# Type rows in two PSUM banks in turn, an edge-count table built 4 nodes at a time, and found weights added one group later: a change to the first graph layer of a GNN kernel

## The chip, the cores and the metric

The kernel runs on one core of a Trainium2 chip. The core has a TensorE (PE in the rows; PEld are its weight loads), a VectorE (DVE), a ScalarE (ACT), a GpSimd (POOL) and a SyncE (SP), each with an instruction stream of its own, and they meet only at semaphores. PSUM, the memory that TensorE writes, has banks of 512 fp32 columns. The metric is device microseconds (us) from start to end of one execution.

## The reference

Only what the change touches is shown. There are 3125 nodes with 256 features and 50000 edges, sorted by destination, and each edge has one of 4 types. Two networks run one after the other. The second has four layers, and each layer is

```
h   = einsum('ni,rio->rno', X, W)             # 4 products per node, one per type
msg = h[etype, src] * inv_deg[:, None]        # inv_deg = 1 / max(count[dst, etype], 1)
agg = segment_sum(msg, dst)
out = agg + X @ root + bias
X   = elu(layer_norm(out) * gamma + beta) + X
```

`inv_deg` is the same in all four layers. The destinations are far from evenly spread (dst = 3125 u^2): the first 128 nodes receive 10299 edges, nodes 1024 to 1151 receive 1683.

## The kernel before

**Tiles, columns and groups.** Nodes are cut into 25 tiles of 128. Edges are cut into 391 columns of 128, and four columns (J) make a group. GpSimd gathers the product rows of the 128 edges of a column from HBM into a ring (line 452, one instruction per column); SyncE counts what has landed (line 340). VectorE writes for each column a 128x128 matrix S that has the edge's weight at (edge, node), and TensorE adds S times the gathered rows to the sum of the tile (`four`, line 670). A column at the border of two tiles is visited in both, so layer 0 has 123 groups: 21 in tile 0, then 9, 7, 6, 6, 5, 5, 5 in tiles 1 to 7, 4 in tiles 8 to 13, 15 and 18, and 3 in the others.

**Layer 0 (`first_layer` on TensorE, the loop under line 1461 on VectorE).** Here the weights aren't known yet. For each group, TensorE's `select` (line 679) forms by one 512-column matmul the type rows of the group's four columns: for every edge the inverse counts of all 128 nodes for that edge's type. VectorE's `find` (line 1389, four instructions per group, one per column) compares the edge's destination with the node numbers, multiplies by the type row, writes S, and leaves the weight it found in `found`; an addition (line 1395) puts four found weights into `inv_c`, which the later layers use. In the middle of a tile all groups use the same four S buffers, so a find waits for the matmul that last read its buffer (`agg_mm`).

On TensorE the order in a tile is: root product (line 659), select of the second group, four matmuls of the first, then per further group the select of the next group and the four matmuls of this one; at the end the select of the next tile's first group, the transpose and the products of the tile before the last one (`messages`, line 598). On VectorE it is: finds of all groups, selector, then the layer norm of the tile before (lines 1257 to 1445).

**The edge-count table.** For nodes 0 to 127, layers 1 to 3 use a table of counts per (source tile, node, type) in place of gathers. It is built in layer 0, in parts called windows. A window covers WD nodes. Each column of 128 edges that touches its nodes is a visit: VectorE makes a one-hot key (line 1316) and a one-hot source (line 1318), TensorE multiplies the two into PSUM (line 634), and ScalarE copies the finished window out (line 812). `WINDOWS` says which windows follow which tile: window t follows tile t, for tiles 0 to 15. Both engines begin a window with three values read from a table into registers (`window_visits`, line 264) and a loop of variable length. On VectorE the window stands behind the layer norm, on TensorE behind the messages.

Of the kernel before, what the change touches and what calls it, by code (L numbers as in the profile page):

```python
# [8 lines left out]
ALU = mybir.AluOpType  # L9
ACT = mybir.ActivationFunctionType  # L10
AX = mybir.AxisListType

P = 128
N = 3125
D = 256
E = 50000
L = 4
R = 4
NT = -(-N // P)
NP = NT * P  # L20
J = 4
# [7 lines left out]
DT = 1  # L29
DN = DT * P  # L30
WD = 8
NW = DN // WD
TRC = NT * R
WQ = 2
VB = 2
WINDOWS = tuple(range(17))
# [38 lines left out]
def program(nc, x, src, dst, etype, eweight, weights, roots, biases, gammas, betas, out):  # L75
# [11 lines left out]
    with ctx:  # L87
# [149 lines left out]
        dense = pw[:, 1, 0:DT * D]  # L237
        half_win = WD * TRC // 2
# [223 lines left out]
        def _(pe):  # L462
# [5 lines left out]
            pe.sem_inc(s["S_ready"], 1)  # L468
# [153 lines left out]
            def edge_pairs(w):  # L622
# [4 lines left out]
                for k in range(2):  # L627
                    nc.tensor.matmul(pw[:, k, 0:half_win], zeros[:, 0:P], zeros[:, 0:1].to_broadcast([P, half_win]), start=True, stop=True)
                with pe.Fori(first, end) as c:
                    n = c + off  # L630
                    pe.wait_ge(s["hot_edges"], n + 1)
                    pe.sem_inc(s["passed"], 1)
                    for k in range(2):
                        m = nc.tensor.matmul(pw[:, k, 0:half_win], hot_src[:, bass.ds(n % VB, 1), :].rearrange("p b n -> p (b n)"),  # L634
                                             hot_key[:, bass.ds(n % VB, 1), k * half_win:(k + 1) * half_win].rearrange("p b n -> p (b n)"),
                                             start=False, stop=True, skip_group_check=True)
                    m.then_inc(s["visit_mm"], 1)
                nc.tensor.matmul(pw[:, 1, 0:1], zeros[:, 0:P], zeros[:, 0:1], start=False, stop=True, skip_group_check=True).then_inc(s["win_mm"], 1)
# [26 lines left out]
            def four(t, c, at, v, landed_at):  # L665

                for j in range(J):
                    pe.wait_ge(s["S_ready"], v + (j + 2))
# [5 lines left out]
            def select(t, c, v):  # L674
# [4 lines left out]
                nc.tensor.matmul(rowb[:], typ_rows[:, bass.ds(c * ROW, P)], inv_sel[:, t % 2, :, :].rearrange("p j n -> p (j n)"),  # L679
# [102 lines left out]
        def _(act):  # L782
# [21 lines left out]
            def window_out(w):  # L804
# [5 lines left out]
                for k in range(2):  # L810
                    d = at + k * WD // 2
                    m = nc.scalar.activation(stage[:, :, d:d + WD // 2, :].rearrange("p t d r -> p d t r"),
                                             pw[:, k, 0:half_win].rearrange("p (d t r) -> p d t r", d=WD // 2, r=R), ACT.Copy)
                m.then_inc(s["win_out"], 1)
# [153 lines left out]
        def _(dve):  # L968
# [411 lines left out]
            def find(t, c, w, at, back):  # L1380
# [176 lines left out]
```

## Time and profile before

| what | us |
|---|---|
| median of 3 runs (2398.38 to 2409.26) | 2408.01 |
| the profiled execution, its own time | 2411.19 |
| its span, first to last instruction | 2409.5 |
| layer 0 with its gathers, about 320 to 1030 us of the span | 710 |
| layers 1 and 2, each | 450 |
| layer 3 with the last norm | 480 |

The profiled execution lies 3.2 us above the median of the runs. Times in the rows count from the first instruction. Mean granted TensorE clock of the span: 0.874 of full speed.

### The profile page before, as it was taken

Reading aid. Unit: us, or ns where it says so; the run is one execution under the profiler, and the core shown is the slowest. Engines: PE = TensorE matmul, PEld = TensorE weight load, DVE = VectorE, ACT = ScalarE, POOL = GpSimd, SP = SyncE. Lnnn points to the kernel's source line nnn. Section 1 sums busy time; section 2 is a strip of 40 time slices with the busy share of each in tenths; the row PEclk is TensorE's granted clock in tenths of the full one; section 3 lists DMA queues with packets and bytes.
Section 4 is the critical chain, followed back from the end, with each engine's and each line's share of the span. In section 5 each row is a group of like instructions: output and inputs, shape, how many; then the busy total and the mean of one; then the engine's idle time right before and its main releaser. Section 6 shows DMA issues by size and latency. Waiting matters only on the chain.

```text
span 2409.5 us, 41670 instructions
## 1 busy us (share of the span) xinstructions
PE 1875.5 (78%) x6754; PEld 1228.8 (51%) x6755; DVE 1334.3 (55%) x4858; ACT 237.9 (10%) x480; POOL 1396.2 (58%) x1511
## 2 busy tenths in 40 slices
PE   3479967777787788868889996788999947778764
PEld 2245544333444445535667663456775625567543
DVE  6683363454555556614456673345566615467776
ACT  2003200000011111100001111000111200000000
POOL 4300047665554546267777774777777567777772
PEclk9589969688888989967899998789999969898888
DMA  5002243233333333445556554455654454455332
GB/s 155 0 1 96 96 140 102 85 105 110 108 104 101 117 101 118 119 155 161 169 182 230 158 154 127 152 171 175 221 189 149 132 195 152 150 177 192 112 118 58
DMA packets 143833, 321.47 MB, mean 133 GB/s; under 512 B 55401, under 2 KB 66779, under 8 KB 143378
## 3 DMA queue, kind: packets, MB, share of 16 engines
q0 software_dynamic: 65664, 179.39, 26.1%
q10 hardware_dynamic: 67046, 128.78, 14.8%
q1 hardware_dynamic: 10972, 11.51, 1.6%
q8 instruction: 66, 1.08, 0.2%
q14 instruction: 85, 0.70, 0.1%
HBM read 253.64 MB, written 65.94 MB: 133 GB/s over the span
## 4 chain that ended last, share of the span: by engine, by line
PE 46%; issue 14%; DVE 14%; POOL 10%; DMA 7%; DVEq 5%; POOLq 1%; ACT 1%; ACTq 0%; SPq 0%
PE acc L670 21%; PE hp L598 11%; POOL space L452 9%; DMA space<-h_rows,idx_now 7%; PE acc L659 3%; PE pw L696 3%; PE pw L634 3%; DVEq L264 2%; PE rowb L679 2%; PE acc L619 2%; DVE S L1389 2%; DVE S L1285 1%; DVE small L1234 1%; DVE S L1402 1%; DVE small L1238 1%
## 5 line engine op out<-in xcount | busy, mean ns | idle before, releaser
L452 POOL DMA_INDIRECT space<-h_rows,idx_now x1368 | 1330.3, 972 | 612.2 <-issue 390.9
L670 PE MATMUL acc<-space,S 128*128 x3432 | 953.8, 425 | 193.1 <-SPq L340 154.6
L670 PEld LDWEIGHTS acc<-space,S 128*128 128x128 f32 x3432 | 674.0, 209 | 418.8 <-issue 321.0
L1402 DVE TENSOR_SCALAR S<-iota,ecol 128x128 f32<-128x128 f32 x1224 | 378.2, 366 | 520.3 <-PE acc L670 409.5
L598 PE MATMUL hp<-held,XT 128*128 128x512 f32 (+1 forms) x800 | 372.5, 609 | 4.7 <-ACT XT L789 4.7
L1389 DVE SCALAR_TENSOR_TENSOR S<-iota,ecol,rowb 128x128 f32<-128x128 f32 x492 | 153.7, 347 | 180.8 <-PE acc L670 164.3
L598 PEld LDWEIGHTS hp<-held,XT 128*128 128x128 f32 x800 | 154.4, 197 | 161.7 <-issue 154.6
L428 POOL COPY idx_now<-idx 128x20 int32 x76 | 19.6, 258 | 298.1 <-DMA h_rows<-hst 297.8
L659 PE MATMUL acc<-held,XT 128*128 128x256 f32 (+1 forms) x388 | 127.5, 460 | 53.9 <-issue 53.9
L800 ACT ACTIVATE hst<-hp 128x512 f32<-128x512 f32 x200 | 119.4, 597 | 482.9 <-PE hp L598 477.6
L659 PEld LDWEIGHTS acc<-held,XT 128*128 128x128 f32 x388 | 83.3, 226 | 101.6 <-issue 92.3
L634 PE MATMUL pw<-space,work 128*128 x192 | 72.9, 478 | 64.1 <-DVE work L1318 55.9
L889 ACT ACTIVATE work<-work 128x256 f32<-128x256 f32 x100 | 41.7, 417 | 819.7 <-DVE work L1441 817.8
L679 PE MATMUL rowb<-inv_sel,held 128*128 128x512 bf16 x123 | 51.8, 422 | 90.1 <-DVE S L1389 71.2
L1285 DVE TENSOR_TENSOR S<-inv_sel,work 128x400 bf16<-128x400 bf16 x196 | 65.8, 392 | 87.2 <-PE acc L619 86.7
L1316 DVE TENSOR_SCALAR space<-space,ecol 128x800 f16 x96 | 45.0, 469 | 77.1 <-issue 45.1
L789 ACT ACTIVATE XT<-tr 128x256 f32<-128x256 f32 x100 | 38.4, 384 | 485.5 <-PE tr L587 475.7
L696 PE MATMUL pw<-space 128*128 128x256 f32 x312 | 81.8, 407 | 0.0
L679 PEld LDWEIGHTS rowb<-inv_sel,held 128*128 x123 | 12.0, 98 | 130.7 <-issue 129.1
L696 PEld LDWEIGHTS pw<-space 128*128 128x128 f32 x312 | 77.3, 327 | 2.4
L634 PEld LDWEIGHTS pw<-space,work 128*128 x192 | 19.5, 102 | 114.4 <-issue 111.7
L696 PE MATMUL pw<-inv_rows,space 128*128 128x256 f32 x288 | 73.4, 398 | 0.0
(329 smaller groups left out, 1330.4 us busy)
## 6 DMA issues: line engine op xcount, KB each, us to landing
h_rows<-hst ACTq DMA_DIRECT2D x100, 512.0 KB, 3.2
space<-h_rows,idx_now POOLq DMA_INDIRECT x1368, 2.8
space<-h_rows ACTq DMA_DIRECT2D x39, 512.0 KB, 4.3
space<-adj_rows ACTq DMA_DIRECT2D x75, 256.0 KB, 4.8
inv_rows<-h_rows ACTq DMA_DIRECT2D x36, 512.0 KB
adj_rows<-space ACTq DMA_DIRECT2D x8, 800.0 KB
x_rows<-X ACTq DMA_DIRECT2D x1, 3200.0 KB, 10.2
held<-x_rows ACTq DMA_DIRECT2D x1, 3200.0 KB, 13.1
```

Of the source, the lines that this page charges most:

```text
L264: return eng.value_load(tab[0:1, bass.ds(col, 1)], min_val=lo, max_val=hi)
L452: pool.indirect_dma_start(ring[:, k, :], None, h_gather, bass.IndirectOffsetOnAxis(ap=idx_now[:, k:k + 1], axis=0)).then_inc(landed[k], 16)
L598: m = nc.tensor.matmul(hp[b][:], XT[:, k, columns_of(t)], rhs, start=k == 0, stop=k == KH - 1)
L634: m = nc.tensor.matmul(pw[:, k, 0:half_win], hot_src[:, bass.ds(n % VB, 1), :].rearrange("p b n -> p (b n)"), hot_key[:, bass.ds(n % VB, 1 ...
L659: nc.tensor.matmul(accs[t % 2][:, 0:D], XT[:, k, columns_of(t)], wts[:, bass.ds(l, 1), k, R * D:NB].rearrange("p a c -> p (a c)"), start=k ...
L670: nc.tensor.matmul(accs[t % 2][:, 0:D], S[:, at * J + j, :], ring[:, bass.ds((c + j) % SLOTS, 1), :].rearrange("p a d -> p (a d)"), start= ...
L679: nc.tensor.matmul(rowb[:], typ_rows[:, bass.ds(c * ROW, P)], inv_sel[:, t % 2, :, :].rearrange("p j n -> p (j n)"), start=True, stop=True ...
L696: m = nc.tensor.matmul(dense, of[:, :, r], h_back[t % 2][:, r * D:(r + 1) * D], start=False, stop=True, skip_group_check=True)
L800: nc.scalar.activation(hst[:, half, b * 512:(b + 1) * 512], hp[b][:], ACT.Copy).then_inc(s["h_out"], 1)
L1285: return v.tensor_tensor(out_ap, iota_j[:, 0:n, :], place[:, g, c, :].unsqueeze(1).to_broadcast([P, n, J]), ALU.is_equal)
L1389: v.scalar_tensor_tensor(out=S[:, at * J + j, :], in0=iota[:, t * P:(t + 1) * P], scalar=dst_c[:, bass.ds(c + j, 1)], in1=rowb[:, j * P:(j ...
L1402: v.tensor_scalar(S[:, at * J + j, :], iota[:, t * P:(t + 1) * P], dst_c[:, bass.ds(c + j, 1)], inv_c[:, bass.ds(c + j, 1)], ALU.is_equal, ...
```

## The change

Three things change, all in layer 0.

1. The PSUM tensor `pw` (two banks) and the bank `rowb` trade places. `select` writes the type rows into one half of `pw` and then the other (`v & J` picks it), and waits only for the finds of the group before the last one. `S_ready` starts J higher for that.
2. A window covers 4 nodes instead of 8, so it fits one bank, `rowb`, with one matmul per visit instead of two. There are 32 windows instead of 16, and four instead of two one-hot buffers (`VB`). Windows 0 to 7 follow tiles 0 to 7, one each; windows 8 to 31 follow tiles 8 to 19, two each.
3. The found weights of a group are added (`add_found`) between the second and third find of the next group, instead of behind the fourth find of their own.

```diff
-WD = 8
+WD = 4
...
-WQ = 2
-VB = 2
-WINDOWS = tuple(range(17))
+WQ = 4
+VB = 4
+WINDOWS = (*range(9), *range(10, 33, 2))
...
-        dense = pw[:, 1, 0:DT * D]
-        half_win = WD * TRC // 2
+        dense = rowb[:, 0:DT * D]
+        window = rowb[:, 0:WD * TRC]
+        type_rows = pw[:].rearrange("p k n -> p (k n)")
...
-            pe.sem_inc(s["S_ready"], 1)
+            pe.sem_inc(s["S_ready"], 1 + J)
...
-                for k in range(2):
-                    nc.tensor.matmul(pw[:, k, 0:half_win], zeros[:, 0:P], zeros[:, 0:1].to_broadcast([P, half_win]), start=True, stop=True)
+                nc.tensor.matmul(window, zeros[:, 0:P], zeros[:, 0:1].to_broadcast([P, WD * TRC]), start=True, stop=True)
...
-                    for k in range(2):
-                        m = nc.tensor.matmul(pw[:, k, 0:half_win], hot_src[:, bass.ds(n % VB, 1), :].rearrange("p b n -> p (b n)"),
-                                             hot_key[:, bass.ds(n % VB, 1), k * half_win:(k + 1) * half_win].rearrange("p b n -> p (b n)"),
-                                             start=False, stop=True, skip_group_check=True)
-                    m.then_inc(s["visit_mm"], 1)
+                    nc.tensor.matmul(window, hot_src[:, bass.ds(n % VB, 1), :].rearrange("p b n -> p (b n)"),
+                                     hot_key[:, bass.ds(n % VB, 1), :].rearrange("p b n -> p (b n)"),
+                                     start=False, stop=True, skip_group_check=True).then_inc(s["visit_mm"], 1)
...
-                    pe.wait_ge(s["S_ready"], v + (j + 2))
+                    pe.wait_ge(s["S_ready"], v + (J + j + 2))
...
-                nc.tensor.matmul(rowb[:], typ_rows[:, bass.ds(c * ROW, P)], inv_sel[:, t % 2, :, :].rearrange("p j n -> p (j n)"),
+                nc.tensor.matmul(type_rows[:, bass.ds((v & J) * P, J * P)], typ_rows[:, bass.ds(c * ROW, P)], inv_sel[:, t % 2, :, :].rearrange("p j n -> p (j n)"),
                                  start=True, stop=True).then_inc(s["t_sel"], J)
...
+            def add_found(c, w):
+
+                dve.wait_ge(s["S_ready"], w + (2 * J + 1))
+                dve.wait_ge(s["inv_add"], w + (J + 1))
+                dve.sem_inc(s["passed"], 1)
+                v.tensor_tensor(inv_c[:, bass.ds(c, J)], inv_c[:, bass.ds(c, J)], found[:, bass.ds(w % (2 * J), J)], ALU.add).then_inc(s["inv_add"], J)
+
-            def find(t, c, w, at, back):
+            def find(t, c, w, at, back, earlier=None):
...
-                                           in1=rowb[:, j * P:(j + 1) * P], op0=ALU.is_equal, op1=ALU.mult,
+                                           in1=type_rows[:, bass.ds((w & J) * P + j * P, P)], op0=ALU.is_equal, op1=ALU.mult,
                                            accum_out=found[:, bass.ds(w % (2 * J) + j, 1)]).then_inc(s["S_ready"], 1)
-                dve.wait_ge(s["S_ready"], w + (J + 1))
-                dve.wait_ge(s["inv_add"], w + (J + 1))
-                dve.sem_inc(s["passed"], 1)
-                v.tensor_tensor(inv_c[:, bass.ds(c, J)], inv_c[:, bass.ds(c, J)], found[:, bass.ds(w % (2 * J), J)], ALU.add).then_inc(s["inv_add"], J)
+                    if j == 1 and earlier:
+                        add_found(*earlier)
```

Line numbers in the rows of the changed kernel are a few lower or higher than in the kernel before. On VectorE the loop over the middle groups of tile 0 stood so before (ISA and REGISTER_ALU are register work of the engine's sequencer, some of it with a wait; lines 1384 to 1389 are the find, 1392 and 1395 the addition):

```order
L1386 REGISTER_ALU [waits agg_mm]
L1387 REGISTER_ALU [waits inv_add]
L1389 ISA [waits t_sel]
L1389 SCALAR_TENSOR_TENSOR S,found<-iota,ecol,rowb 128x128
L1384 REGISTER_ALU
L1389 ISA [waits agg_mm]
L1389 SCALAR_TENSOR_TENSOR S,found<-iota,ecol,rowb 128x128
...
L1392 REGISTER_ALU
L1395 ISA [waits S_ready,inv_add]
L1395 TENSOR_TENSOR ecol<-ecol,found 128x4
```

The same loop now, up to the third find (lines 1386 to 1391 are the find, 1377 and 1380 the addition):

```order
L1391 ISA [waits t_sel]
L1391 REGISTER_ALU
L1391 ISA
L1391 SCALAR_TENSOR_TENSOR S,found<-iota,ecol,pw 128x128
L1386 REGISTER_ALU
L1391 ISA [waits agg_mm]
L1391 ISA
L1391 SCALAR_TENSOR_TENSOR S,found<-iota,ecol,pw 128x128
L1377 REGISTER_ALU
L1380 ISA [waits S_ready,inv_add]
L1380 REGISTER_ALU
L1380 TENSOR_TENSOR ecol<-ecol,found 128x4
```

The addition moved between the second and third find, and every find has one more register instruction ahead of it, since the half of `pw` is picked at run time.

On VectorE, behind the layer norm of tile 8 (line 1445 is its last instruction), the two windows now follow one another, each with its three table values (line 265), here up to the second window's first key:

```order
L1445 SCALAR_TENSOR_TENSOR X<-work 128x256 [waits n_exp,n_elu]
...
L1307 ISA
L1311 ISA [waits visit_mm]
...
L1311 TENSOR_SCALAR space<-space,ecol 128x400
...
L1313 TENSOR_SCALAR work<-space,work 128x128
...
L1307 COMPARE_AND_BRANCH
L265 TENSOR_LOAD tab
L265 ISA x2
...
L1307 UNCONDITIONAL_BRANCH
...
L1311 ISA [waits visit_mm]
...
L1311 TENSOR_SCALAR space<-space,ecol 128x400
```

Before there was one such loop behind the layer norms of tiles 0 to 15 and none behind those of tiles 16 to 24. The keys are 400 instead of 800 wide.

On TensorE, at the same place, the second window begins with its own three table values and waits for ScalarE's copy of the first (`win_out`):

```order
L633 ISA [waits hot_edges]
...
L633 MATMUL rowb<-space,work 128x400
...
L629 COMPARE_AND_BRANCH
L636 MATMUL rowb<-zeros 128x1
L265 TENSOR_LOAD tab
L265 ISA x2
...
L628 MATMUL rowb<-zeros 128x400 [waits win_out]
L629 UNCONDITIONAL_BRANCH
```

A visit has one matmul of line 633 where it had two of line 634, and the wait for the copy comes right behind the window that is copied instead of one tile later.

## Rows read from the trace of the kernel before

**Rows 1.** Busy us of each engine in layer 0: PE, PEld, DVE, ACT, POOL, clock.

```profile
320.00:1030.00 710.00, 541.67 (x1831) 307.67 (x1830) 386.03 (x1779) 63.50 (x132) 387.13 (x417) 0.85 0.37 108
```

**Rows 2.** Who waited for whom, 400 to 1030 us: total, times, longest.

```profile
DVE S L1389 <- PE acc L670: 144.7, 86, 3.5
...
PE rowb L679 <- DVE S L1389: 60.1, 59, 2.4
PE pw L634 <- DVE work L1318: 55.9, 67, 4.1
```

**Rows 3.** Timeline, TensorE: root products that open tiles 1, 6, 8, 16, 20.

```profile
467.00 2.06 PE L659 MATMUL acc<-held,XT 128*128 128x256 f32 x4
...
647.24 2.06 PE L659 MATMUL acc<-held,XT 128*128 128x256 f32 x4
...
704.35 2.06 PE L659 MATMUL acc<-held,XT 128*128 128x256 f32 x4
...
891.36 2.06 PE L659 MATMUL acc<-held,XT 128*128 128x256 f32 x4
...
950.82 1.03 PE L659 MATMUL acc<-held,XT 128*128 128x256 f32 x4
```

**Rows 4.** Timeline, one round between two groups of tile 6.

```profile
654.20 1.99 PE L670 MATMUL acc<-space,S 128*128 x8
...
656.37 0.35 DVE L1389 SCALAR_TENSOR_TENSOR S<-iota,ecol,rowb 128x128 f32<-128x128 f32 x1
...
657.04 0.39 PE L679 MATMUL rowb<-inv_sel,held 128*128 128x512 bf16 x1 [0.85 <-DVE S L1389]
...
657.41 1.99 PE L670 MATMUL acc<-space,S 128*128 x8
```

**Rows 5.** Timeline, VectorE: layer norm, five visits and next tile's first find.

```profile
662.58 0.43 DVE L1257 BATCH_NORM_STATS2 st<-acc 128x6 f32<-128x256 f32 x1
...
669.39 0.48 DVE L1316 TENSOR_SCALAR space<-space,ecol 128x800 f16 x1 [2.06 <-issue]
...
670.40 0.43 DVE L1316 TENSOR_SCALAR space<-space,ecol 128x800 f16 x1 [0.38 <-issue]
...
674.96 0.35 DVE L1389 SCALAR_TENSOR_TENSOR S<-iota,ecol,rowb 128x128 f32<-128x128 f32 x1 [0.42 <-issue]
```

**Rows 6.** The columns of rows 1, for the window of tile 0 (20 visits).

```profile
441.00:467.00 26.00, 17.29 (x43) 4.45 (x44) 14.59 (x44) 0.00 (x0) 16.97 (x18) 0.53 0.34 96
```

**Rows 7.** Timeline, VectorE: tile 16, which has no window behind it.

```profile
905.38 0.35 DVE L1389 SCALAR_TENSOR_TENSOR S<-iota,ecol,rowb 128x128 f32<-128x128 f32 x1 [0.18 <-issue]
...
910.32 0.35 DVE L1389 SCALAR_TENSOR_TENSOR S<-iota,ecol,rowb 128x128 f32<-128x128 f32 x1 [3.25 <-PE acc L670]
...
914.19 0.43 DVE L1257 BATCH_NORM_STATS2 st<-acc 128x6 f32<-128x256 f32 x1
```

**Rows 8.** Register work by line: ns min/median/max, first and last start.

```profile
L264 DVEq TENSOR_LOAD <-tab x417: 296/303/1100, 65.0 to 2392.0; - x139
L264 DVEq FUSED_REGOPS  x417: 183/190/211, 65.4 to 2392.4; - x139
...
L1389 DVEq FUSED_REGOPS  x492: 93/93/146, 355.1 to 1011.2; - x164
```

**Rows 9.** Timeline, GpSimd: gathers of columns 24 and 83, all between them follow closely.

```profile
359.65 0.95 POOL L452 DMA_INDIRECT space<-h_rows,idx_now  x1 [6.16 <-PE acc L670]
...
437.14 0.97 POOL L452 DMA_INDIRECT space<-h_rows,idx_now  x1 [0.30 <-PE acc L670]
```

**Rows 10.** Window operations by line: ns min/median/max, first and last start.

```profile
L1316 DVE TENSOR_SCALAR space<-space,ecol x96: 427/428/633, 440.4 to 889.4; 128x800 f16 x96
...
L1318 DVE TENSOR_SCALAR work<-space,work x96: 235/249/473, 440.8 to 889.8; 128x128 f16 x96
...
L812 ACT ACTIVATE space<-pw x32: 497/501/505, 467.2 to 892.0; 128x400 f32<-128x400 f32 x32
```

**Rows 11.** The columns of rows 2, tiles 6 to 24 (645 to 1030 us).

```profile
PE rowb L679 <- DVE S L1389: 34.5, 30, 2.4
```

More of the change, by code:

```diff
@@ L632, in edge_pairs @@
                     pe.sem_inc(s["passed"], 1)
-                    for k in range(2):
-                        m = nc.tensor.matmul(pw[:, k, 0:half_win], hot_src[:, bass.ds(n % VB, 1), :].rearrange("p b n -> p (b n)"),
-                                             hot_key[:, bass.ds(n % VB, 1), k * half_win:(k + 1) * half_win].rearrange("p b n -> p (b n)"),
-                                             start=False, stop=True, skip_group_check=True)
-                    m.then_inc(s["visit_mm"], 1)
-                nc.tensor.matmul(pw[:, 1, 0:1], zeros[:, 0:P], zeros[:, 0:1], start=False, stop=True, skip_group_check=True).then_inc(s["win_mm"], 1)
+                    nc.tensor.matmul(window, hot_src[:, bass.ds(n % VB, 1), :].rearrange("p b n -> p (b n)"),
+                                     hot_key[:, bass.ds(n % VB, 1), :].rearrange("p b n -> p (b n)"),
+                                     start=False, stop=True, skip_group_check=True).then_inc(s["visit_mm"], 1)
+                nc.tensor.matmul(window[:, 0:1], zeros[:, 0:P], zeros[:, 0:1], start=False, stop=True, skip_group_check=True).then_inc(s["win_mm"], 1)
             pe.wait_ge(s["y_ready"], NT)
@@ L809, in window_out @@
                 act.wait_ge(s["win_mm"], w + 1)
[L810 to L814, printed above, removed]
+                nc.scalar.activation(stage[:, :, at:at + WD, :].rearrange("p t d r -> p d t r"),
+                                     window.rearrange("p (d t r) -> p d t r", d=WD, r=R), ACT.Copy).then_inc(s["win_out"], 1)
                 if w % WQ == WQ - 1:
@@ L1461, in _ @@
                 with dve.Fori(lo_t + J, last_t, J) as c:
-                    find(t, c, w_t + c, 1 - t % 2, 1)
+                    find(t, c, w_t + c, 1 - t % 2, 1, (c - J, w_t + c - J))
                 if t + 1 < NT:
                     selector(t + 1)
-                find(t, last_t, w_t + last_t, t % 2, 0)
+                find(t, last_t, w_t + last_t, t % 2, 0, (last_t - J, w_t + last_t - J))
+                add_found(last_t, w_t + last_t)
                 if t > 0:
```

## Prediction

> **What bounds the kernel now.** I read the stretches first. Layers 1 to 3 keep their code, so only the 710 us of layer 0 can move; TensorE is busy for 542 of them, GpSimd for 387, VectorE for 386 [rows 1]. No engine is full, so I read the chain of waits next. From 400 us on VectorE waits 144.7 us for the matmuls that still read its S buffers, and TensorE waits 60.1 us, in 59 pieces, for the finds that must be done before a select may overwrite the one bank of type rows, and 55.9 us for the one-hots of windows [rows 2]. The two engines pass the work to and fro, and the timeline shows what each hand-over costs.
>
> Tile 0 is another matter. Columns 24 to 83 are gathered one behind the other from 359.65 to 437.14 [rows 9], 1.31 us each, and the finds of tile 0 keep up easily. Tiles 1 to 24 are paced by three pieces of the VectorE/TensorE chain:
>
> - *A round between two middle groups* takes 3.21 us (654.20 to 657.41); TensorE needs 0.39 + 1.99 = 2.38 of it, and stands for the rest because its select waits for the last find [rows 4].
> - *Layer norm and window.* From the start of a norm (662.58) to the first visit is 6.81 us, 2.06 of them an opening in which only the three table values are read; then five visits and the next tile's first find come 5.57 later, so a visit is worth 1.1 us [rows 5]. The window of tile 0 takes 26 us for 20 visits [rows 6]; its first matmuls lie inside that, so I take 1.22 per visit, at a granted clock of 0.53, near 1.2 GHz.
> - *A tile without a window* has 3.25 us of waiting in the finds, for matmuls that stand behind messages, and then goes on into its norm [rows 7].
>
> **The change part by part.** I count visits from the edges, since a visit is a column that touches a window's nodes. Before there are 96: 20 behind tile 0, 35 behind tiles 1 to 5, 10 behind tiles 6 and 7, 31 behind tiles 8 to 15. After there are 112: 15, 26 behind tiles 1 to 5, 7 behind 6 and 7, 46 behind 8 to 15, and 18 behind 16 to 19, which had none.
>
> *Type rows in two banks.* Select now waits for finds that are one group older, so a middle round can fall from 3.21 to TensorE's own 2.38: 0.83 saved. I count it n-3 times in a tile of n groups, since the first finds wait for VectorE's own table loads and the last select already has its finds. That is 18 rounds in tiles 1 to 5, 4 in tiles 6 and 7, 7 in tiles 8 to 15, 1 in tiles 16 to 19, none later.
>
> *A register instruction more per find, and the addition.* Register work of a find takes 0.093 us [rows 8]. In the first and last group of a tile nothing hides it: eight times, 0.8 us, and the addition inside the last find is on the path too; against this the additions that stood behind other finds leave it. I book 0.45 per tile net, between 0 and 1.0. Tile 0 hides it behind its gathers.
>
> *Narrower visits.* A key of 800 takes 0.428 us, the 128-wide one-hot 0.249 [rows 10]. That is 0.27 ns per column, so 400 columns fewer save 0.107 us. Four one-hot buffers also take away most of the wait for a matmul two visits back. I book 0.92 per visit instead of 1.1, between 0.85 (the two operations and a little register work) and 1.0 (only the key shorter). In tile 0, where one matmul of 400 replaces two, I book 0.8: it is the clocked-down TensorE that sets the pace there.
>
> *A second window behind a tile.* It begins with three loads of 0.30 and 0.19 [rows 8], 1.5 us, and gaps as in the 2.06 opening. I book 1.9, bounds 1.3 (loads run ahead of the visits' end) and 3.1 (TensorE begins its own loads only after its last visit, and waits for the copy of 0.50 [rows 10]). I take 1.9 because the copy and TensorE's loads run while VectorE does its own three loads. Tiles 16 to 19 get two openings, and I book 3.6 per pair: 1.7, a little under the 2.06 of [rows 5], and 1.9.
>
> *The clock.* The root product takes 2.06 behind a window and 1.03 where there was none [rows 3], so tiles 16 to 19 also lose about 1.0 in all.
>
> *Booked at nothing.* The additions between finds lie under the wait for S buffers. The table's DMAs move the same bytes. ScalarE's copy is half as long and as hidden as before where a tile has one window; without that cover it costs 0.50 per window.
>
> The sum, in us:
>
> - tiles 0 to 5: visits 20 x 1.22 + 35 x 1.1 = 62.9 become 15 x 0.8 + 26 x 0.92 = 35.9, -27.0; rounds 18 x 0.83 - 5 x 0.45 = 12.7 saved; together -39.7
> - tiles 6 and 7: visits 11.0 become 6.4, -4.6; rounds -(4 x 0.83 - 0.9) = -2.4; together -7.0
> - tiles 8 to 15: visits 34.1 become 42.3, +8.2; eight second openings +15.2; rounds -(7 x 0.83 - 3.6) = -2.2; together +21.2
> - tiles 16 to 19: visits 16.6, openings 14.4, rounds 1.8 - 0.83 = +1.0, clock +1.0; together +33.0
> - tiles 20 to 24: 5 x 0.45 = +2.3
>
> That is +9.8. The gathers allow the first line: the last column of tile 1, 32 columns behind column 83, starts at 437.14 + 32 x 1.31 = 479 and needs about 3 more to land, while TensorE would want it at some 476 (467.00 [rows 3] less the 12.4 that the window of tile 0 loses, and nine rounds of 2.4); the 5 to 6 us are partly hidden, since VectorE's norm of tile 0 runs in that time. The profiled execution takes 2411.2, so 2421.0 after; it lies 3.2 above the median of the runs, which gives 2417.8, and I say **2418**, 0.4% above before. Fewer than 12 us (0.5%) a measurement of this kernel can hardly tell from no change.
>
> **The rivals.**
>
> *The forecast case, chance 0.44*: gains early, losses late, 2404 to 2430.
>
> *TensorE never waits for finds again, chance 0.24.* All 60.1 us go, not the 24.9 that I book for 30 rounds. In tiles 6 to 24 the wait is 34.5 us [rows 11], where I book 12 x 0.83 - 19 x 0.45 = 1.4; that is 33.1 more. In the early tiles the gathers leave room for some 6.5 more. The sum becomes 9.8 - 39.6 = -29.8, so 2378; if half of it comes true, 2398. I give it 2386 (2378 to 2398). For it: the wait stands in every tile. Against it: a wait for the finds of a tile's first group comes from VectorE's late start, and then becomes a wait of the matmuls for S. The Trainium skill says this in "Perfetto Trace Analysis", Matmuls: independent matmul groups should rotate through different PSUM banks, so that one's evacuation overlaps the next group's matmuls. By that rule alone the type rows gain all of this, and the windows, which now share one bank where a window had two, lose some; rows 4 agree with the first half, and no row here shows two windows in a row.
>
> *The second window is bound by TensorE's serial start (slower), chance 0.18.* From the last visit TensorE must do three loads, wait for ScalarE's copy, clear the bank and only then begin; VectorE gets four visits ahead and then waits. Its price is the upper bound of 3.1 for an opening, 1.2 more for each of 12 pairs, +14: 2432. It decides (slower than 0.5%) from about 0.3 us per pair on. For it: TensorE waits for one-hots 55.9 us [rows 2], so it starts late anyway. Against it: this wait shows that TensorE is the earlier of the two at a window.
>
> *The gathers hold tiles 1 to 5 (slower), chance 0.12.* If GpSimd, which must wait for ring space that TensorE frees, can't keep its 1.31 per column while TensorE is faster, the first line of the sum gives only some 24 of its 39.7, and the total is +25: 2433. For it: the last column of tile 1 lands 5 to 6 us late by the reckoning above. Against it: from tile 6 on columns are few for the time of a tile.
>
> **How the numbers follow.** The forecast is the likeliest case. The range reaches from the middle of the first rival to a little above the two slower ones, 2390 to 2437. Faster by over 0.5% means below 2396, slower above 2420. The first rival brings 0.20 to faster and 0.04 to no change. The forecast case lies close under the upper bound, with 0.03 below, 0.28 between and 0.13 above. The two slower rivals bring 0.26 to slower and 0.04 to no change, and 0.02 stays for a gain that I don't see. Together: faster 0.25, same 0.36, slower 0.39.
>
> **What would show it.** In the changed profile a middle round of tile 6 is 2.4, and the wait of select for finds is almost gone from the chain of waits; if it still stands there, the first edit does nothing. A visit period is 0.92, and an opening of a second window about 1.9 from the first one's end. The root products [rows 3] come at about 607 for tile 6 (647.24 before), 658 for tile 8 (704.35), 866 for tile 16 (891.36) and 958 for tile 20 (950.82). A tile 6 before 600 would show that the gathers gave more room than I think, one after 615 that they hold it; tile 20 well before 945 would say that openings or rounds are cheaper, after 970 that TensorE's serial start binds. A slower layer 1 would be a mistake of another kind, since nothing there is moved.

## The result

The changed kernel is slower: 2450.7 us (median of 4) against 2407.0 (median of 4), a ratio of 1.0189 (95% interval 1.0164 to 1.0215). The prediction was 2418 with a range of 2390 to 2437, so the time lies above the range.

Layer 0 takes the whole difference. The first row below is the window table of the changed kernel over layer 0 (us from start to end, length, then busy us and instruction counts of PE, PEld, DVE, ACT and POOL, then the clock, the DMA share and GB/s), the others are its root products that open tiles 1, 6, 8, 16 and 20.

```profile
320.00:1075.00 755.00, 540.76 (x1743) 303.56 (x1774) 398.40 (x1814) 61.00 (x132) 386.52 (x418) 0.82 0.35 103
```

```profile
458.92 2.06 PE L657 MATMUL acc<-held,XT 128*128 128x256 f32 x4
...
620.93 2.06 PE L657 MATMUL acc<-held,XT 128*128 128x256 f32 x4
...
673.91 2.06 PE L657 MATMUL acc<-held,XT 128*128 128x256 f32 x4
...
892.39 2.06 PE L657 MATMUL acc<-held,XT 128*128 128x256 f32 x4
...
990.20 2.06 PE L657 MATMUL acc<-held,XT 128*128 128x256 f32 x4
```

No engine does much more work than before: TensorE is busy for 541 us in both, VectorE for 398 after 386 [rows 1]. The stretch is longer by time in which both of them stand idle. Set against [rows 3], the root products give the account by stage; the column "predicted" holds the prediction's five lines.

| up to the root product of | predicted, us | measured, us | how |
|---|---|---|---|
| tile 6 | -39.7 | -26.3 | 620.93 - 647.24 |
| tiles 6 to 8 | -7.0 | -4.1 | 52.98 - 57.11 |
| tiles 8 to 16 | +21.2 | +31.5 | 218.48 - 187.01 |
| tiles 16 to 20 | +33.0 | +38.4 | 97.81 - 59.46 |
| tiles 20 to 24 | +2.3 (five tiles) | +2.4 | from tile 20 to tile 24 |

The pattern, gains early and losses late, is the one forecast; the gains are too small and the losses too large. The waits of the changed kernel from 400 to 1050 us (total us, times, longest) stand against [rows 2]:

```profile
DVE S L1391 <- PE acc L668: 117.0, 81, 4.0
...
PE rowb L633 <- DVE work L1313: 99.6, 82, 5.7
...
DVE S L1391 <- issue: 37.4, 86, 3.1
...
PE pw L677 <- DVE S L1391: 17.3, 30, 2.1
...
PE acc L668 <- DVE S L1391: 13.1, 15, 2.2
PE acc L668 <- SPq L341: 13.0, 23, 1.3
```

TensorE's wait of select for finds fell from 60.1 to 17.3 us, as the change intended, but its wait for one-hots rose from 55.9 to 99.6, and "issue" (waiting for nothing that the view names) now stands ahead of VectorE's finds for 37.4 us, after 9.4. A wait of TensorE's group of four for finds is new, 13.1 us; the third find of a group now stands behind an addition. The next rows show why. Timeline of the changed kernel in tile 2, first TensorE and then VectorE, over one middle round:

```profile
506.37 0.39 PE L677 MATMUL pw<-inv_sel,held 128*128 128x512 bf16 x1 [0.41 <-DVE S L1391]
506.74 2.00 PE L668 MATMUL acc<-space,S 128*128 x8
509.09 0.39 PE L677 MATMUL pw<-inv_sel,held 128*128 128x512 bf16 x1 [0.35 <-DVE S L1391]
```

```profile
508.38 0.35 DVE L1391 SCALAR_TENSOR_TENSOR S<-iota,ecol,pw 128x128 f32<-128x128 f32 x1 [0.74 <-PE acc L668]
...
508.77 0.35 DVE L1391 SCALAR_TENSOR_TENSOR S<-iota,ecol,pw 128x128 f32<-128x128 f32 x1
...
509.31 0.16 DVE L1380 TENSOR_TENSOR ecol<-ecol,found  x1 [0.18 <-issue]
509.66 0.35 DVE L1391 SCALAR_TENSOR_TENSOR S<-iota,ecol,pw 128x128 f32<-128x128 f32 x1 [0.19 <-issue]
...
510.04 0.35 DVE L1391 SCALAR_TENSOR_TENSOR S<-iota,ecol,pw 128x128 f32<-128x128 f32 x1
...
511.13 0.35 DVE L1391 SCALAR_TENSOR_TENSOR S<-iota,ecol,pw 128x128 f32<-128x128 f32 x1 [0.73 <-PE acc L668]
```

A round is 2.72 us on TensorE and 2.75 on VectorE (508.38 to 511.13), and VectorE stands 0.73 ahead of the next first find. The label says that it waits for a matmul. The chain that ended last (the work that ended last, followed back to what released it), taken for such a round alone, says otherwise. Its line on shares, for 506.3 to 509.3 of the changed kernel, and below it for 528 to 531.5, three visits of a window:

```profile
by line: issue 36.3%; DVE S L1391 24.2%; DVEq L1391 21.9%; DVEq L1380 7.0%; DVEq L1461 3.9%; DVE ecol L1380 2.2%; DVEq L1379 1.7%; DVEq L1388 1.3%; DVEq L1389 1.3%; DVEq L1390 0.7%
```

```profile
by line: issue 45.5%; DVEq L1311 17.7%; DVE work L1313 16.3%; DVE space L1311 13.2%; DVEq L1307 9.1%; DVEq L1313 4.9%; DVEq L1310 1.8%
```

DVEq is the register work of VectorE's sequencer. No row of TensorE is in either chain: in these two stretches VectorE follows its own list of instructions without a break. The same holds for the rounds of tile 3 (537 to 548, 2.1% TensorE), but not for all tiles. In tile 6, where the prediction put its sign, the selects of the changed kernel come 3.26, 3.05 and 2.82 apart, and TensorE's matmuls hold most of the chain (its line for 625.9 to 635):

```profile
625.90 0.38 PE L677 MATMUL pw<-inv_sel,held 128*128 128x512 bf16 x1
...
629.16 0.39 PE L677 MATMUL pw<-inv_sel,held 128*128 128x512 bf16 x1 [0.33 <-DVE S L1391]
...
632.21 0.39 PE L677 MATMUL pw<-inv_sel,held 128*128 128x512 bf16 x1 [0.35 <-DVE S L1391]
...
635.03 0.39 PE L677 MATMUL pw<-inv_sel,held 128*128 128x512 bf16 x1 [0.20 <-DVE S L1391]
```

```profile
by line: PE acc L668 58.6%; issue 13.7%; PE pw L677 10.9%; DVE S L1391 8.9%; DVEq L1391 6.2%; DVEq L1461 0.7%; DVEq L1388 0.6%; DVEq L1379 0.5%; DVE inv_sel L1372 0.5%; DVEq L1390 0.2%
```

In the kernel before, the same line for 654 to 660.7 (rounds of tile 6), and below it for 669.3 to 675 (the window of [rows 5]), read:

```profile
by line: PE acc L670 59.6%; PE rowb L679 17.6%; issue 17.4%; DVE S L1389 5.7%; DVEq L1389 2.8%; DVEq L1388 0.3%
```

```profile
by line: PE pw L634 53.4%; issue 37.4%; DVE work L1318 4.3%; DVE space L1316 2.0%; DVEq L1312 1.7%; DVEq L1316 1.0%; DVEq L1318 0.8%
```

So in these stretches TensorE's matmuls held rounds and visits before the change; VectorE's list is what came up behind them.

A further view of the changed kernel: VectorE behind the norm of tile 7, with two windows (three visits, then four) of which the first key of each and the last key of the first are shown.

```profile
693.82 0.32 DVE L1311 TENSOR_SCALAR space<-space,ecol 128x400 f16 x1 [2.08 <-issue]
...
694.87 0.32 DVE L1311 TENSOR_SCALAR space<-space,ecol 128x400 f16 x1 [0.44 <-issue]
...
695.90 0.32 DVE L1311 TENSOR_SCALAR space<-space,ecol 128x400 f16 x1 [0.53 <-issue]
...
698.75 0.32 DVE L1311 TENSOR_SCALAR space<-space,ecol 128x400 f16 x1 [2.35 <-issue]
...
699.78 0.32 DVE L1311 TENSOR_SCALAR space<-space,ecol 128x400 f16 x1 [0.53 <-issue]
```

A key is 0.32 instead of 0.43, and visits still follow at 1.03 (694.87 to 695.90, 698.75 to 699.78). The second opening costs 2.85 - 1.03 = 1.82; the wait ahead of its first key, 2.35 here, is 2.15 to 2.78 in the twelve pairs.

The last rows are the last group of tile 6 in the changed kernel, from its first find to the norm, and its first find in the kernel before, where the norm started at 662.58 [rows 5]:

```profile
634.36 0.35 DVE L1391 SCALAR_TENSOR_TENSOR S<-iota,ecol,pw 128x128 f32<-128x128 f32 x1
...
636.49 0.43 DVE L1252 BATCH_NORM_STATS2 st<-acc 128x6 f32<-128x256 f32 x1
```

```profile
661.03 0.34 DVE L1389 SCALAR_TENSOR_TENSOR S<-iota,ecol,rowb 128x128 f32<-128x128 f32 x1
```

It takes 2.13 where it took 1.55, and nearly the same two numbers stand in most tiles.

### The profile page after: what moved, and what is told of

It reads as the page before. It is cut to its first block, busy times and chain, and to the rows that moved or that the text cites. A ratio compares the mean times of both kernels' runs of the same rounds, so it can differ in the third digit from the quotient of the medians.

```text
span 2448.1 us, 43047 instructions
## 1 busy us (share of the span) xinstructions
PE 1875.4 (77%) x6658; PEld 1228.1 (50%) x6691; DVE 1345.4 (55%) x4890; ACT 235.4 (10%) x480; POOL 1390.9 (57%) x1511
## 4 chain that ended last, share of the span: by engine, by line
PE 41%; issue 15%; DVE 14%; POOL 10%; DVEq 8%; DMA 7%; POOLq 1%; ACT 1%; ACTq 0%; SPq 0%; another core or an unknown queue 0%
PE acc L668 20%; PE hp L599 10%; POOL space L453 9%; DMA space<-h_rows,idx_now 7%; PE acc L657 3%; DVEq L265 3%; PE rowb L694 3%; DVE S L1391 2%; PE acc L620 2%; DVEq L1391 1%; DVE S L1280 1%; DVE small L1229 1%; DVE small L1233 1%; POOLq L265 1%; DVE work L1438 1%
## 5 line engine op out<-in xcount | busy, mean ns | idle before, releaser
L668 PE MATMUL acc<-space,S 128*128 x3432 | 969.5, 429 | 217.8 <-SPq L341 166.8
L1391 DVE SCALAR_TENSOR_TENSOR S<-iota,ecol,pw 128x128 f32<-128x128 f32 x492 | 168.3, 347 | 187.5 <-PE acc L668 135.0
L633 PE MATMUL rowb<-space,work 128*128 x112 | 53.8, 480 | 110.1 <-DVE work L1313 99.6
L1311 DVE TENSOR_SCALAR space<-space,ecol 128x400 f16 x112 | 37.7, 336 | 112.1 <-issue 97.5
L633 PEld LDWEIGHTS rowb<-space,work 128*128 x112 | 11.5, 103 | 157.2 <-issue 157.2
L694 PE MATMUL rowb<-space 128*128 128x256 f32 x312 | 82.7, 411 | 0.0
L694 PEld LDWEIGHTS rowb<-space 128*128 128x128 f32 x312 | 78.0, 327 | 3.0
L694 PE MATMUL rowb<-inv_rows,space 128*128 128x256 f32 x288 | 73.4, 398 | 0.0
L1229 DVE SCALAR_TENSOR_TENSOR small<-small 128x1 f32<-128x1 f32 x300 | 66.4, 221 | 10.6
L694 PEld LDWEIGHTS rowb<-inv_rows,space 128*128 128x128 f32 x288 | 71.0, 331 | 0.1
```

Source lines behind the costliest of these rows:

```text
L633: nc.tensor.matmul(window, hot_src[:, bass.ds(n % VB, 1), :].rearrange("p b n -> p (b n)"), hot_key[:, bass.ds(n % VB, 1), :].rearrange("p ...
L668: nc.tensor.matmul(accs[t % 2][:, 0:D], S[:, at * J + j, :], ring[:, bass.ds((c + j) % SLOTS, 1), :].rearrange("p a d -> p (a d)"), start= ...
L694: m = nc.tensor.matmul(dense, of[:, :, r], h_back[t % 2][:, r * D:(r + 1) * D], start=False, stop=True, skip_group_check=True)
L1229: v.scalar_tensor_tensor(out=rsv[k][:], in0=rs[k][:], scalar=rs[k][:], in1=vhalf[:], op0=ALU.mult, op1=ALU.mult).then_inc(sem, 1)
L1391: v.scalar_tensor_tensor(out=S[:, at * J + j, :], in0=iota[:, t * P:(t + 1) * P], scalar=dst_c[:, bass.ds(c + j, 1)], in1=type_rows[:, bas ...
```

## The experiments

Theory A, formed from these chains: VectorE's own stream of instructions (register work, branches, table values) sets the pace of visits, of openings and, in the changed kernel, of middle rounds. Theory B, the rival: widths of operands and hand-overs between the engines set it, as the prediction had it. For the visits of the kernel before, the chain above already speaks for B. All ratios are against the kernel before, with 95% intervals; the changed kernel's is 1.0189 (1.0164 to 1.0215).

**The parts by themselves.** Three kernels take the change apart, since the second part alone makes room for the first.

```diff
 # one_bank: the changed kernel without its first part
-            pe.sem_inc(s["S_ready"], 1 + J)
+            pe.sem_inc(s["S_ready"], 1)
...
-                nc.tensor.matmul(type_rows[:, bass.ds((v & J) * P, J * P)], typ_rows[:, bass.ds(c * ROW, P)], inv_sel[:, t % 2, :, :].rearrange("p j n -> p (j n)"),
+                nc.tensor.matmul(type_rows[:, 0:J * P], typ_rows[:, bass.ds(c * ROW, P)], inv_sel[:, t % 2, :, :].rearrange("p j n -> p (j n)"),
...
-                                           in1=type_rows[:, bass.ds((w & J) * P + j * P, P)], op0=ALU.is_equal, op1=ALU.mult,
+                                           in1=type_rows[:, j * P:(j + 1) * P], op0=ALU.is_equal, op1=ALU.mult,
```

> The changed kernel with its first part undone: type rows in one bank, at a fixed place, so each find has one register instruction less. Theory A (VectorE's own instruction stream sets the pace of finds and visits): a middle round goes back from 2.75 to about 3.2, 0.46 x 30 = +14; the eight finds of the first and last group of 24 tiles lose 0.1 each, -19; together 2446 (2438 to 2456), hardly another time than 2450.7. Theory B (the hand-over between TensorE and VectorE sets the pace, and the second bank gains what was booked for it): the rounds come back in full and registers cost nothing, 2468 or more.

```diff
 # add_own: the changed kernel without its third part
-                    if j == 1 and earlier:
-                        add_found(*earlier)
+                add_found(c, w)
...
```

> The changed kernel with its third part undone: each addition stands behind the fourth find of its own group again. Theory A: the stream of instructions is as long as before, but each addition now waits for the find just ahead of it, some 0.3 per group where VectorE is the bound (middle rounds 2.75 to about 3.0): 2458 (2452 to 2468). Theory B: TensorE sets the rounds, an addition is hidden anyway: 2451 (2446 to 2454).

The third, only_win4, has both edits.

> The kernel before with the second part alone: windows of 4 nodes, as the changed kernel places them; one bank of type rows, addition behind its own find. Theory A (a visit costs 1.03 of VectorE's instruction stream whatever the key's width): tile 0's window 12 less, 97 visits x 1.03 in place of 76 x 1.1 is +16, 12 second openings x 1.85 = +22, four first openings of 2.05 = +8, clock +1: +35, 2442 (2432 to 2452). Theory B (a visit gets shorter with its key, as booked before: 0.92): +35 less 11, 2428 (2420 to 2433).

Measured: only_win4 1.0165 (1.0137 to 1.0192), one_bank 1.0219 (1.0194 to 1.0244), add_own 1.0219 (1.0193 to 1.0246). The windows of 4 nodes alone cost 40 us, as A's sum had it within 5 us and B's had not. Parts 1 and 3 add to that only 0.24% together, less than the intervals can separate, and each without the other adds 0.54%. For add_own A's 2458 (ratio 1.021) lies inside the interval, and B's 2451 (1.018) just below it. For one_bank A was too low: the time was to be 2446 (1.016) and the rounds 3.2. They are 3.53; this is TensorE in one_bank, tile 2:

```profile
516.13 0.39 PE L677 MATMUL pw<-inv_sel,held 128*128 128x512 bf16 x1 [1.17 <-DVE S L1391]
...
519.66 0.39 PE L677 MATMUL pw<-inv_sel,held 128*128 128x512 bf16 x1 [1.17 <-DVE S L1391]
```

With one bank, an addition between the second and the third find makes the fourth find later, and select waits for that one: its wait is 1.17 where it was 0.85 [rows 4]. So part 3 needs part 1. B's 2468 for one_bank came nearer the time (its ratio would be 1.025, a little above the interval), but its reason, that the second bank gains what was booked for it, isn't borne out: in add_own, with the register instructions that it needs and without part 3, the second bank gains nothing over only_win4.

**One register instruction per find.** Nothing else of the change is in this kernel. Like the changed kernel it has one short register operation more per group besides (123 in all).

```diff
 # before_reg, on the kernel before
-                                           in1=rowb[:, j * P:(j + 1) * P], op0=ALU.is_equal, op1=ALU.mult,
+                                           in1=rowb[:, bass.ds(j * P + (w & 1) * (1 if j == 0 else -1), P)], op0=ALU.is_equal, op1=ALU.mult,
```

> The kernel before with one more register instruction ahead of each find and nothing else: the type rows are addressed by a register that always gives the same place. Theory A: in the first and last group of a tile nothing hides it, 8 x 0.1 x 24 = +19, and a fourth find in a middle round is 0.1 later, +3: 2427 (2420 to 2434). Theory B: register work is done ahead while the engine waits for TensorE, 2407 (2402 to 2412).

Measured: 1.0130 (1.0093 to 1.0168), some 31 us, more than A's 20 and far from B's none. The extra is in the rounds, which were to lose 0.1. TensorE in tile 6:

```profile
667.82 0.39 PE L679 MATMUL rowb<-inv_sel,held 128*128 128x512 bf16 x1 [2.05 <-DVE S L1389]
...
671.60 0.39 PE L679 MATMUL rowb<-inv_sel,held 128*128 128x512 bf16 x1 [1.40 <-DVE S L1389]
```

The select comes 3.78 after the one ahead of it where it took some 3.2 in the kernel before [rows 4]; in tiles 2 and 3 it is 3.57 to 3.63. One register instruction of 0.093 [rows 8], sitting between the finds, is paid four times a group, 0.37.

**Width of the key.** Only a quarter of the changed kernel's key is written (the buffers are cleared once ahead of it, which the cut leaves out).

```diff
 # key100, on the changed kernel
-                    v.tensor_scalar(hot_key[:, bass.ds(n % VB, 1), :].rearrange("p b n -> p (b n)"), iota_h, float(w * WD * TRC),
+                    v.tensor_scalar(hot_key[:, bass.ds(n % VB, 1), 0:TRC].rearrange("p b n -> p (b n)"), iota_h[:, 0:TRC], float(w * WD * TRC),
```

> The changed kernel, in which a visit writes only the first 100 of the key's 400 columns (edges of the other three nodes of a window are left out of the edge-count table, so the output is not the reference's). Theory A (the instruction stream of VectorE sets a visit's pace): the key's operation falls from 0.324 to some 0.24, and a visit still takes 1.03; time as the changed kernel, +1.8% (1.6 to 2.1%) over before. Theory B (the width of the key is paid): 112 x 0.08 = 9 less, +1.4%.

Measured: 1.0172 (1.0133 to 1.0211), which covers both theories. The timeline of VectorE decides:

```profile
492.01 0.25 DVE L1312 TENSOR_SCALAR space<-space,ecol 128x100 f16 x1 [0.52 <-PE rowb L633]
...
493.05 0.25 DVE L1312 TENSOR_SCALAR space<-space,ecol 128x100 f16 x1 [0.30 <-issue]
...
494.07 0.25 DVE L1312 TENSOR_SCALAR space<-space,ecol 128x100 f16 x1 [0.52 <-PE rowb L633]
...
495.11 0.25 DVE L1312 TENSOR_SCALAR space<-space,ecol 128x100 f16 x1 [0.53 <-PE rowb L633]
```

The label names TensorE three times, but the chain from 491.5 to 495.5 has no row of it:

```profile
by line: issue 47.0%; DVEq L1312 18.9%; DVE space L1312 11.6%; DVE work L1314 11.4%; DVEq L1308 10.4%; DVEq L1314 4.2%; DVEq L1311 2.1%
```

Keys of 100, 400 and 800 columns take 0.25, 0.32 and 0.43 us, and a visit takes 1.03, 1.03 and at least 1.01 [rows 5]. From 400 to 100 columns the width buys nothing; at 800 TensorE held the visit.

**An opening read twice.**

```diff
 # open_twice, on the kernel before
-            return entry(eng, T_BL + w, 0, NC - 1), entry(eng, T_BH + w, 1, NC), entry(eng, T_BO + w, 0, NW * NC)
+            for again in range(2):
+                values = entry(eng, T_BL + w, 0, NC - 1), entry(eng, T_BH + w, 1, NC), entry(eng, T_BO + w, 0, NW * NC)
+            return values
```

> The kernel before, in which both engines read the three table values of a window twice. Theory A (an opening is serial work of VectorE's sequencer, on the path): 1.8 more for each of 16 windows, +29 us, 1.012 of before. Theory B (TensorE's opening is the one that counts, and it lies behind VectorE's norm): nothing on the path but VectorE's reading ahead while the last operation of the norm runs, under +10 us, 1.004.

Measured: 1.0196 (1.0156 to 1.0236), +47 us, above both; A's direction, not its size. In the trace the waits ahead of the 16 windows are 3.9 to 5.0, where [rows 5] had 2.06, and 40 longer in all. The edit lengthens TensorE's opening too, but in the chain of one such opening (681.9 to 686.7) only VectorE's rows stand. Four of its values took some 0.30 each and the last 0.92, so the price of a value isn't fixed.

**Two visits per turn.** The loop takes two columns a turn, in two fixed buffers, on VectorE and likewise on TensorE; the table's counts are rounded up to even ones, and a column too many matches no node of the window.

```diff
 # pairs_before on the kernel before, pairs_after likewise on the changed one
-                with dve.Fori(first, end) as c:
-                    n = c + off
-                    dve.wait_ge(s["visit_mm"], n + 1)
+                with dve.Fori(first, end, 2) as c:
+                    for i in range(2):
+                        dve.wait_ge(s["visit_mm"], (c + off) + (i + 1))
...
+                        v.tensor_scalar(hot_key[:, i, :], iota_h, float(w * WD * TRC), edge_key[:, bass.ds(c + i, 1)], ALU.add, ALU.is_equal)
```

> The kernel before, with two visits in each turn of the loop, in two fixed buffers; a window with an odd number of visits takes one column more, which adds nothing to its counts (51 turns and 102 visits in place of 96). No operand gets narrower. Theory A: with one branch and fewer register instructions per visit, a visit falls to 0.75 to 0.85: 102 x 0.8 = 82 in place of 110, 0.987 to 0.992 of before. Theory B (a visit's pace is the hand-over and the operations themselves): six visits more, 1.002.

> The changed kernel with the same loop of two visits per turn (65 turns, 130 visits in place of 112). Theory A: 130 x 0.72 = 94 in place of 115: 1.010 of before, against 1.019. Theory B: 18 visits more, 1.025.

Measured: pairs_before 0.9922 (0.9889 to 0.9955) and pairs_after 1.0068 (1.0048 to 1.0089), both faster than what they are built on although they do more visits. A's 0.987 to 0.992 is met at its upper end, its 1.010 is beaten, and B's 1.002 and 1.025 lie outside both intervals. VectorE in pairs_before, tile 6:

```profile
655.94 0.43 DVE L1319 TENSOR_SCALAR space<-space,ecol 128x800 bf16<-128x800 f16 x1 [1.92 <-issue]
...
656.45 0.47 DVE L1319 TENSOR_SCALAR space<-space,ecol 128x800 bf16<-128x800 f16 x1
...
657.62 0.52 DVE L1319 TENSOR_SCALAR space<-space,ecol 128x800 bf16<-128x800 f16 x1 [0.54 <-PE pw L634]
```

Two keys of 800 columns come 0.51 apart, and a turn takes 1.68, now with a wait for TensorE. Since both engines' loops were unrolled, and TensorE held the visits of the kernel before, pairs_before doesn't say whose shorter list brought the gain; pairs_after starts from visits in whose chain VectorE stood alone (528 to 531.5 above). pairs_before is faster than both kernels of the study, by 0.8% than the kernel before.

**Openings read early.** Built on the two above.

```diff
 # early_before and early_after
                 if t + 1 < NT:
                     visits = tile_visits(dve, t + 1)
+                values = {w: window_visits(dve, w) for w in windows_after(t)}
...
-                    edge_pairs(w)
+                    edge_pairs(w, values[w])
```

> The kernel before with two visits per turn, in which VectorE reads the three table values of a window behind the finds of the tile's first group, where it waits some 3.3 us for matmuls anyway, and not behind the norm. Theory A (the opening is on the path as VectorE's own work): an opening of 2.06 falls to some 0.3, 0.45 of it comes back since the wait has only 1.4 left beside the tile's own loads; 16 x 1.3 = 21 less, 0.9922 becomes 0.983 (0.980 to 0.987) of before. Theory B (VectorE then only waits for TensorE's opening instead): under 5 less, 0.990 or more.

> The changed kernel with both: two visits per turn, and the values of a tile's one or two windows read behind its first finds. Theory A: 8 tiles with one window gain 1.3 each, 12 with two gain 3.7 - 2.3 = 1.4 each or more: 27 less, 1.0068 becomes 0.996 (0.990 to 1.000) of before, and stays behind the kernel before with the same two edits. Theory B: the second windows then wait for TensorE's serial start, under 10 less, 1.003 or more.

Measured: 1.0008 (0.9992 to 1.0025) and 1.0130 (1.0097 to 1.0163): both slower than without the edit, by 0.9% and 0.6%. A failed here. B's bounds (0.990 or more, 1.003 or more) hold, but B expected a small gain and a wait for TensorE, and the rows show neither. VectorE in early_before, from the norm's last instruction to the first find of the second group:

```profile
633.56 0.42 DVE L1446 SCALAR_TENSOR_TENSOR X<-work 128x256 f32<-128x256 f32 x1 [0.23 <-ACT work L888]
634.00 0.43 DVE L1319 TENSOR_SCALAR space<-space,ecol 128x800 bf16<-128x800 f16 x1
...
646.85 0.35 DVE L1390 SCALAR_TENSOR_TENSOR S<-iota,ecol,rowb 128x128 f32<-128x128 f32 x1 [6.08 <-issue]
```

The opening behind the norm is gone (633.56 + 0.42 to 634.00), but the find ahead of which the values are now read stands for 6.08 us, all "issue", where it was 3.41 in pairs_before. The wait that I meant to use had no slack: it is itself made of the reading of the tile's own three values (line 264 has 55.5% of the chain from 632.9 to 637.2 of pairs_before). Read there, some of the six values take 0.65, 0.99 and 1.01 us in the chain.

**The additions left out**, in both kernels.

```diff
 # no_add_after and no_add_before
-                dve.wait_ge(s["S_ready"], w + (2 * J + 1))
-                dve.wait_ge(s["inv_add"], w + (J + 1))
-                dve.sem_inc(s["passed"], 1)
-                v.tensor_tensor(inv_c[:, bass.ds(c, J)], inv_c[:, bass.ds(c, J)], found[:, bass.ds(w % (2 * J), J)], ALU.add).then_inc(s["inv_add"], J)
+                dve.sem_inc(s["inv_add"], J)
```

> The changed kernel without the additions of found weights and their two waits (the later layers then use weights of zero, so the output is not the reference's); a semaphore is counted up in their place. Theory A (the stream of VectorE is the bound of a middle round, and the addition stands in it): a middle round falls from 2.75 to TensorE's 2.4, 54 x 0.35 = 19, and the last group of a tile is 1.0 shorter, 24 in all; 1.019 of before becomes 1.001 (0.997 to 1.006). Theory B (TensorE's 2.0 of matmuls and its way to the next select set the 2.75): only the last group's 0.5 behind its finds, 1.014.

> The kernel before without the same additions and waits (weights of zero in the later layers, too). Theory A: a middle round stays at 3.21, since its addition lies in VectorE's wait; the first and the last group of a tile lose some 0.6 each, 24 x 1.2 = 29: 0.988 (0.984 to 0.992). Theory B: the additions are hidden there too, 0.998.

Measured: no_add_after 1.0032 (1.0015 to 1.0048), no_add_before 0.9971 (0.9957 to 0.9986). The additions cost 38 us in the changed kernel (1.0189 less 1.0032, of 2410), near A's 43, and 7 in the kernel before, where B's 0.998 was right and A's 0.988 wrong. There they were hidden except in a tile's last group: from its first find to the norm it is 1.08 without them in most tiles, after 1.55, and 24 x 0.47 = 11 is already more than the 7. In the changed kernel this stretch falls from 2.13 to 1.26. The chain's shares for 506.5 to 509.2 of no_add_after:

```profile
by line: PE acc L668 91.3%; PE pw L677 14.3%; issue 7.1%; DVEq L1388 3.2%; DVE S L1388 0.9%
```

With the additions gone, TensorE is the bound of this round of tile 2 again, at 508.74 to 511.30, 2.56 us; with them it was VectorE.

## Why the prediction was wrong

The prediction's window terms (visits, openings, clock) add up to +23.8 and its terms for rounds, register instructions and additions to -14.0. By the ratios the windows cost 40 (only_win4), and the other two parts bring 6 more on top of them where 14 were to be gained. So of a miss of some 36 (45.5 by the ratio, where 9.8 was forecast) 16 lie with the windows and 20 with the finds.

**"Narrower visits": failed.** The prediction took 0.107 us off a visit for the narrower key and booked 0.92 behind tiles 1 to 19 and 0.8 in tile 0. Before, TensorE's matmuls held the visit (53.4% of the chain of a window), so the width of VectorE's key was not what it waited for; in the changed kernel VectorE's list holds it, at 1.03 with a key of 400 or of 100 (key100). This is 97 x 0.11 + 15 x 0.23 = 14 us. A visit was read off engine rows ([rows 5, 10]), in which the operations seem to leave 0.4 of idle; the chain of the changed kernel shows that idle to be the work. The page "Perfetto Trace Analysis" of the Trainium skill, section Sequencer Loop, says that a sequencer hands engine instructions to a queue and carries out control instructions itself; the DVEq pieces in the chain agree.

**"A middle round can fall to TensorE's own 2.38": failed in size.** It fell from 3.21 to 2.72 in tile 2, 0.49 instead of 0.83, and the 30 rounds that were counted, from first find to first find, from 103.0 to 88.9 us in the two traces: 14.1 instead of 24.9, 10.8 short. The step of the sum was right that select would wait far less; it left out that VectorE's list of one group (four finds with a longer register part each, one addition in the middle, one branch) takes 2.75. In tile 6 the rounds are longer still, and there TensorE's four matmuls, 1.99 in [rows 4], took 2.26 to 2.67, once with a wait of 0.41 for the find behind the addition; why they took 2.26 without such a wait stays open. no_add_after shows who the bound is in tile 2; even there a round is 2.56, so TensorE needs about 0.2 more than I read, and what stands ahead of its select (0.20 to 0.41, named "DVE S" though the finds that select needs are older) stays open.

**"A register instruction more per find, and the addition": failed.** I booked 0.45 a tile, 10.8 in all, and the additions between finds at nothing, as lying under the wait for S buffers; in the chain of a round of tile 2 no such wait is left. The last group alone, first find to norm, grew by 0.58 a tile, 14, and the step from the first find of the group ahead of it by 0.2, 5 (59.8 to 64.6 over 24 tiles); that is some 8 more than booked. In the kernel before, before_reg puts the register part at 31 us over 24 tiles, 1.3 a tile, and no_add_after against no_add_before shows the additions moved from a place where they cost 7 us to one where they cost 38. The shorter rounds pay this back, so that parts 1 and 3 end near zero: only_win4 at 1.0165 holds nearly the whole result. The prices of these runs overlap with the rounds above and are not to be added to them.

**"A second window behind a tile": right; "the clock": right in its sign.** Booked 1.9, measured 1.82 (the two windows of the changed kernel above). The root product that opens tile 20 takes 2.06 where it took 1.03; no run shows what that costs by itself. Tiles 16 to 19 came within 5.4 of 33.0, of which 18 x 0.11 = 2.0 is the visits' price. Between tiles 8 and 16 the miss is 10.3, of which 46 x 0.11 = 5.1 is the visits'; only_win4 divides the rest: it takes 218.3 for that stretch, +31.3 where the window terms gave +23.4, so 2.8 more belong to the windows, from no cause that a run shows, and the finds, booked at -2.2, bring +0.2.

**The rivals.** The first (TensorE never waits for finds again) came true in its wait, 60.1 to 17.3, and not in its gain; "Perfetto Trace Analysis" of the Trainium skill (section Matmuls) was right about the overlap that rotating banks give, and by that rule alone add_own would have been faster than only_win4, which it is not. The second (TensorE's serial start, 2432) gave a time nearer the result, and its sign came, a tile 20 after 970 (990.20), but its reason was wrong: the second opening is no dearer than booked, and in the chain of it (696 to 698.75) only VectorE's instructions stand. The third (gathers hold tiles 1 to 5, 15 us more) also points the right way by its check, a tile 6 after 615, and has a small share: TensorE's wait for landed columns from 400 us on rose from 5.9 us to 13.0 (SPq in the waits above, never over 1.3), and in the chain from 459 to 1047 a transfer of gathered rows stands twice, in tiles 1 and 4, where the kernel before had none:

```profile
472.65 2.79 DMA space<-h_rows,idx_now
...
569.13 2.82 DMA space<-h_rows,idx_now
```

Either way it is 6 or 7 us, not 15.

## What to carry to other kernels

In a loop of short operations with run-time addresses, read the chain that ended last over two or three turns before pricing an operation: if the sequencer's register pieces fill it, as in the visits here, narrower operands buy nothing, and what counts is instructions per turn, run-time offsets among them. A wait that two engines share has a second tenant behind it; removing the first uncovers that one, here VectorE's list, at 2.75 a round where TensorE's 2.38 was expected, and at 1.03 a visit. Work that costs little where it stands, like the additions, is not free to move.

## What the runs showed of the hardware

One value read from a table into a VectorE register mostly took 0.30 us behind the norm (once 0.92, in open_twice), but up to 0.65, 0.99 and 1.01 behind the finds of a tile's first group in early_before. Why wasn't tried.
